# Unread products on TensorE in its waits, ahead of four kinds of stages of an attention and expert kernel

### Which function is being tuned?

```
x: (4, 1024, 128)
h   = layernorm(x) * norm_w + norm_b                      # layer 1: attention over channels, one head
w   = softmax(einsum("ncq,nck->nqk", q, k * scale))       #   128 x 128 for each sequence
out = einsum("nqk,nck->ncq", w, v) @ proj_w.T + proj_b + x
h   = gelu(rmsnorm(x) @ ternary(w_up).T)                  # layer 2: 128 -> 512 -> 128
out = rmsnorm(h) @ ternary(w_down).T
q,k = rope(x @ Wq.T + bq), rope(x @ Wk.T + bk)            # layer 3: 16 heads of 8, 1024 tokens
out = softmax(q k.T * scale) @ v @ Wo.T + bo
for each of 4 groups of tokens:                           # layer 4: 24 experts, top 2, capacity limited
    combine, dispatch = top2_dispatch(x, Wg, C)
    h   = relu(layer_norm(experts_1(x)))                  #   128 -> 512, combined, normalised
    out = experts_2(h)                                    #   512 -> 128, combined
```

### Which lines change?

In four places TensorE computes products whose results nobody reads. They write into PSUM buffers that are free at that time. The first place has one product of 512 columns, the second 16, the third 10, and the heads of the second, third and fourth group of the experts 3 each. In the third place and in the experts, waits come ahead of them, for buffers or inputs that they touch and for the first addition of the group before.

```diff
@@ -655,6 +655,7 @@
                 s_wk = mm(pT[1][0:1, b * P:(b + 1) * P], Gs[:, b, D:D + 1], wks[:], start=True, stop=True)
             s_wk.then_inc(r_mm, 1)
+            mm(pO[1][:], wqs[:], ZT[:, 0:CH], start=True, stop=True)
             pe.wait_ge(r_done, 2)
@@ -777,6 +778,9 @@
                 for j in range(4):
                     tr = nc.tensor.transpose(f_pT[k][:, j * P:(j + 1) * P], R["Z"][:, 4 * k + j, :], ident[:])
                 tr.then_inc(n_mm1, 1)
+                if k == 0:
+                    for i in range(16):
+                        mm(pF[0][:], R["up_t"][:, 0:P], f_ZT[:, 0:CH], start=True, stop=True)
         R["used"] = used
@@ -1094,6 +1098,9 @@
             pe.wait_ge(ok_done, 1)
             mm(pT[0:1, 0:1], ok[:, 1:2], R["ones"][0:ROWS_N, 0:1], start=True, stop=True).then_inc(ok_mm, 1)
+            pe.wait_ge(ab_read, 4 * NCH)
+            for i in range(10):
+                mm(pA[0][:], wab[:, 0, :], transposed(0, CH), start=True, stop=True)
         R["used"] = used
@@ -2184,6 +2191,11 @@
                 if m % NB == 0:
+                    if m:
+                        pe.wait_ge(R["rows_done"], GR)
+                        pe.wait_ge(add_done, TPB * (m - NB) + 1)
+                        for i in range(3):
+                            mm(pM[:], ident[:], W1[:, i, :], start=True, stop=True)
                     for c in range(FC):
                         h_transposes(m, c)
```

### What did one profiled run look like?

How to read it: one execution, slowest core, us unless ns; L and a number is a source line. 1 busy time by engine, 2 the same in 40 slices (tenths; PEclk the granted TensorE clock), 3 DMA queues, 4 the chain that set the end, 5 groups by cost and what they waited for, 6 DMA issues and landing times. The chain is left out here.

```text
span 1139.9 us, 19289 instructions
## 1 busy us (share of the span) xinstructions
PE 919.4 (81%) x6642; PEld 427.6 (38%) x6642; DVE 586.5 (51%) x1983; ACT 776.8 (68%) x1138; POOL 342.8 (30%) x327
## 2 busy tenths in 40 slices
PE   3959878649999999999899999989678679787540
PEld 3745654311122222222222233223556337357540
DVE  7499978640134344444552543335323226586767
ACT  1246665659999999999899998945544434656320
POOL 6322514562000000000000003045855662655623
PEclk9669988778999999999899999989799879898865
DMA  5000003662443121211121112648767444566341
GB/s 166 1 1 1 1 1 74 160 152 90 153 127 90 42 61 43 61 38 52 36 62 44 46 45 58 184 122 234 151 135 208 138 109 133 180 215 168 108 111 53
DMA packets 92667, 109.69 MB, mean 96 GB/s; under 512 B 12189, under 2 KB 66206, under 8 KB 92458
## 3 DMA queue, kind: packets, MB, share of 16 engines
q1 hardware_dynamic: 79060, 78.80, 23.2%
q0 software_dynamic: 11264, 27.80, 10.7%
q10 hardware_dynamic: 2262, 2.06, 0.6%
HBM read 68.90 MB, written 39.71 MB: 95 GB/s over the span
## 5 line engine op out<-in xcount | busy, mean ns | idle before, releaser
L1636 ACT ACTIVATE s_e<-s_ps 128x1024 f32<-128x1024 f32 x512 | 476.8, 1068 | 15.4 <-PE s_ps L1806 14.1
L1819 PE MATMUL s_acc<-s_e,s_v 128*32 128x512 f32 x2048 | 276.2, 612 | 0.7 <-ACT s_e L1636 0.7
L1254 POOL DMA_INDIRECT x_in<-x_tokens,rows_of x72 | 72.2, 1002 | 465.6 <-DVE rows_of L1410 427.2
L1806 PE MATMUL s_ps<-qk 51*128 51x512 bf16 x1024 | 181.6, 390 | 27.0 <-ACT s_e L1636 10.2
L1806 PEld LDWEIGHTS s_ps<-qk 51*128 51x128 bf16 x1024 | 41.2, 93 | 278.5 <-ACT s_e L1636 255.4
L2250 ACT ACTIVATE qk<-e_pn,ln_hid 128x384 f32<-128x384 f32 x96 | 63.1, 665 | 85.7 <-PE e_pn L2139 36.9
L2125 PE MATMUL e_ph<-w,qk 128*32 128x512 f32 x576 | 90.6, 653 | 29.3 <-ACT e_hs L2218 15.3
L2155 PE MATMUL e_py<-w,qk 128*96 128x128 f32 x768 | 108.9, 292 | 0.2 <-issue 0.2
L2155 PEld LDWEIGHTS e_py<-w,qk 128*96 128x96 f32 x768 | 98.3, 179 | 0.0
L1254 POOL DMA_INDIRECT v_all<-h_rows,rows_of x54 | 55.5, 1028 | 78.8 <-DVE e_hs L2297 23.4
L1254 POOL DMA_INDIRECT e_ya<-y_rows,take x64 | 65.7, 1026 | 38.5 <-DMA y_rows<-e_ys 19.3
(11 more groups left out here) (453 smaller groups left out, 1437.5 us busy)
## 6 DMA issues: line engine op xcount, KB each, us to landing
h_rows<-e_hs SPq DMA_DIRECT2D x54, 256.0 KB
w<-in_w SPq DMA_DIRECT2D x10, 768.0 KB, 6.3
qk<-parts_q SPq DMA_DIRECT2D x60, 96.0 KB
qk<-parts_k SPq DMA_DIRECT2D x60, 96.0 KB
h_rows<-x_res SPq DMA_DIRECT2D x16, 256.0 KB
qk<-parts_k SPq DMA_DIRECT2D x60, 64.0 KB
parts_q<-b_parts SPq DMA_DIRECT2D x16, 192.0 KB, 2.8
parts_k<-b_parts SPq DMA_DIRECT2D x16, 192.0 KB, 2.8
```

Source lines behind the costliest of these rows:

```text
L1254: nc.gpsimd.indirect_dma_start(dst, None, rows, bass.IndirectOffsetOnAxis(ap=idx, axis=0), compute_op=op).then_inc(R["landed"][k % FLIGHT] ...
L1636: nc.scalar.activation(E[g % 4][:, 2 * pair:2 * pair + 2, :], pS[BUFFER["score", 2 * g + pair]][:].rearrange("p (a s) -> p a s", a=2), ACT ...
L1806: last = nc.tensor.matmul(pS[BUFFER["score", 2 * g + pair]][:, a * CH:(a + 1) * CH], K[c % 2][rows, pair, j * P:(j + 1) * P], Q[c % 2][row ...
L1819: last = nc.tensor.matmul(acc[hu % 2][32 * h:32 * h + 32, :], V4[c % 2][:, j, h, :], E[g % 4][:, h, :], start=j == 0, stop=j == TB - 1)
```

### How long did it take before?

| | us |
|---|---|
| median of 3 executions | 1143.71 |
| profiled execution | 1141.75 |
| its span | 1139.9 |
| TensorE busy with products | 919.4 (81%) |
| ScalarE busy | 776.8 (68%) |
| VectorE busy | 586.5 (51%) |
| GpSimd busy | 342.8 (30%) |

### What was predicted before the run?

The prediction took TensorE at half clock after a wait, with engines waiting for it, as the bound at the four places. Its terms, -3 + 3 + 2 - 4 = -2 us, gave 1141.5 us against 1143.7, range 1131 to 1151.

### Did it help?

The edit cost 0.86% of the run time.

The changed kernel is slower: 1151.67 us against 1143.03 us in the medians, a ratio of 1.0086 with a 95% interval of 1.0062 to 1.0111. The profiled execution has a span of 1146.1 us against 1139.9 us. The mean granted clock of TensorE rose from 0.903 to 0.913. So the clock rose as it was meant to, at least in part, and the time was still lost.

The account below looks back on a forecast made before the run.

Parts of the forecast that it names:

- four terms: Layer 1 -3 us, end of the first block +3, end of the projections +2, expert heads -4, summed to -2 us.
- the credit of 2 to 3 us: Second block's start: first products at full clock, instead of 2.05 us each, give back 2 to 3 us.
- the room at the second border: End of the projections: a wait of 7.34 us, against ten products taking about 11 us.
- The saving of 4 us in the experts: Three expert heads: removing a half-speed stretch worth about 2 us each, partly taken by later waits, gives -4 us.
- The rival that was named for the slower side: Clock drops in layer 1 and at the heads; both overlong rows pass in full, +4 and +4 us: 1152 us.
- +3 us predicted: End of the first block: 16 products outlast the wait, second block starts some 6 us late, partly given back: +3 us.
- VectorE as the engine that sets the pace: Second block: VectorE sets the pace behind its first products at full clock, so +3 us is carried.
- +2 us predicted: End of the projections: attention starts 3 to 4 us late, full clock then returns 1 or 2 us: +2 us.
- -3 us predicted: Layer 1: one product keeps the clock up, saving about 4 us; -3 us, allowing for the clock staying low.
- The cost was hidden: Expert heads: three products, 2.6 us, precede transposes that wait 3.11 us for ScalarE, hiding most of their cost.

### Why was the prediction wrong?

The main cause of the loss is that two rows of unread products are longer than the waits they stand in, and that they stand at the ends of blocks, where every other engine waits for TensorE. The 16 products took 13.90 us where the wait was 7.44 us and moved the start of the projections by 5.6 us. The ten took 11.85 us where some 5.6 us were free and moved the start of the attention by another 6.2 us. With these two rows alone the kernel took 1.0106 of the time before. With both taken out, and all other unread products kept, it took 0.9994. With both kept but cut to 8 and 3 products, so that they end inside the waits, it took 0.9975 (0.9933 to 1.0016), against 1.0086 (1.0062 to 1.0111) for the whole change.

The prediction summed four terms to -2 us, 1141.5 us (1143.7 less 2 is 1141.7), in a range of 1131 to 1151; measured were 1151.67 us. Two steps failed in the main: the credit of 2 to 3 us for a faster clock behind the 16 products, and the room at the second border, taken as 7.34 us. The saving of 4 us in the experts did not appear either. The rival that was named for the slower side, both overlong rows passing in full to the end at 4 us each for 1152 us, has the right mechanism at the two borders. That its figure is right too is luck: the starts moved by 5.6 and 6.2 us, the attention gave 2.6 us back, and its condition that the clock stays low at the heads of the experts did not hold (it was 1.00 behind the second group's head).

**The 16 products: direction right, +3 us predicted.** The lengths were right: about 14 us against a wait of 7.44 us, a start some 6 us late. The step that failed is that the faster clock behind them would give half of it back at the end. Locally it gave what was predicted: the first product of the projections ran at full clock, 1.10 us instead of 2.05. But the projections as a whole took 73.88 us, and in three kernels without the row 72.8 to 75.1 us. VectorE opens that block with 2.5 us of its own statistics, in either kernel, so its first reading of a product moved only from 3.87 to 2.46 us after TensorE's first product of the block. Its second reading moved from 7.57 to 4.69 us, 2.9 us sooner. The lines of these two readings, from the kernel before and then the changed one:

```profile
175.06 0.75 DVE L993 SCALAR_TENSOR_TENSOR b_ta<-b_pa,b_bab,b_cs 128x512 f32<-128x512 f32 x1 [1.34 <-PE b_pb L1081]
178.76 0.75 DVE L993 SCALAR_TENSOR_TENSOR b_ta<-b_pa,b_bab,b_cs 128x512 f32<-128x512 f32 x1 [0.92 <-PE b_pb L1081]
```

```profile
180.12 0.75 DVE L997 SCALAR_TENSOR_TENSOR b_ta<-b_pa,b_bab,b_cs 128x512 f32<-128x512 f32 x1
182.35 0.74 DVE L997 SCALAR_TENSOR_TENSOR b_ta<-b_pa,b_bab,b_cs 128x512 f32<-128x512 f32 x1
```

The lead did not last: at the third reading it was 1.6 us (11.90 against 10.31 us) and at the fourth 1.1 us (15.12 against 14.03 us). TensorE, ahead as it was, now waited for ScalarE's normalised rows, and its clock fell behind that wait. The transposes of these rows, before and then after the change, and the window of the changed kernel that follows (its length, busy time of TensorE's products, weight loads, VectorE, ScalarE and GpSimd, the clock, the DMA share and GB/s):

```profile
180.59 0.66 PE L1061 MATMUL b_pt<-ident,b_z 128*128 128x128 f32 x4 [0.22 <-ACT b_z L900]
```

```profile
186.37 1.11 PE L1065 MATMUL b_pt<-ident,b_z 128*128 128x128 f32 x4 [2.43 <-ACT b_z L904]
...
186.00:188.00 2.00, 1.63 (x8) 1.63 (x9) 1.90 (x14) 1.88 (x4) 0.00 (x0) 0.51 0.00 0
```

The clock fell at this place in all three kernels with the 16 products (0.51, 0.50 and 0.50 in these 2 us). It stayed at 1.00 in the kernel before, and also in the one with eight products, where the wait was as long (2.44 us); why it fell in the one case and not in the other is open. I had named VectorE as the engine that sets the pace, and then carried a gain of the block's first microseconds to its end all the same. With the 16 products alone added, the kernel took 1.0048 of the time before (1.0021 to 1.0076), some 5.5 us more.

**The ten products: +2 us predicted.** The length of 11 us was nearly right (11.85), but the start of the attention came 6.2 us late and not 3 to 4. I compared the row with the idle time of TensorE, 7.34 us, as if its end were the start of the next block. The block begins some time after the last engine has left the one before: in the changed kernel the unread products end at 263.51 us and the scores start at 265.27 us, 1.76 us later. That time at the border is part of the 7.34 us, so the room was some 5.6 us. The kernel before says the same: from the end of its last product (246.49 us) to the end of SyncE's last issue of stores (252.06 us) it is 5.57 us. A row of three products, 5.49 us long, fitted into it, and the scores began no later after the last product that is read (7.49 against 7.53 us). The gain behind the row was a little larger than predicted: the attention took 490.03 us instead of 492.63. That is a net +3.6 us in the traces; with the ten products alone added, the kernel took 1.0058 of the time before (1.0010 to 1.0106), an interval that holds 3.6 us as well as more.

**Layer 1: -3 us predicted, -2.0 measured.** The first transposes of layer 2 begin at 81.33, 80.94 and 80.83 us in three kernels with the product, and at 82.59 to 83.44 us in four without it; the means are 2.0 us apart. The clock did not stay up, which the prediction had allowed for: the stretch from 41 to 60 us, at clock 0.56 before, is still at 0.55. The clock only fell 2 us later: the first product wholly at half clock starts at 43.01 instead of 41.14 us, and more of the small products were done by then. The gain does not show in the time of the whole kernel: layer 2 behind it took 77.6 to 80.6 us in these seven kernels, with no change to its own code.

**The heads of the experts: -4 us predicted, no gain found.** The cost was hidden, as predicted: from the head of the second group to the end of ScalarE's wait behind it, that is to the second transposes, it was 3.98 us before (884.18 to 888.16) and 3.97 us with the three products ahead, with those of the experts and of layer 1 alone (880.70 to 884.67). The clock also stayed up. In that kernel the stretch from the head to the next first products ran at clock 1.00 and took 10.9 us, where the kernel before took 14.8 us at 0.77. Windows of the kernel before, then of that one, with the columns as above:

```profile
884.10:898.90 14.80, 9.68 (x64) 9.08 (x61) 5.69 (x12) 10.27 (x25) 10.94 (x11) 0.77 0.56 179
```

```profile
880.60:891.50 10.90, 9.98 (x70) 7.50 (x67) 5.90 (x12) 9.98 (x24) 8.05 (x8) 1.00 0.62 203
```

But these 4 us are not shown to come from the products. The same stretch took 11.9 us at clock 0.86 in the kernel with the products at the two borders alone, and 11.6 us at 0.85 in the one with the 16 alone, both without products at the heads. With them it took 12.9 us in the kernel with the shortened rows, 16.1 us where only the heads had products, and 26.4 us in the whole change. The window of the last, and the waits in it, in which ScalarE waited for something outside the engines, and TensorE for ScalarE:

```profile
893.20:919.60 26.40, 11.71 (x70) 8.88 (x67) 6.07 (x13) 10.53 (x26) 17.20 (x18) 0.75 0.44 129
...
918.21 0.67 ACT L2262 ACTIVATE qk<-e_pn,ln_hid 128x384 f32<-128x384 f32 x1 [8.57 <-remote]
...
918.93 0.90 PE L2146 MATMUL e_pn<-ident,x_res 128*128 128x128 f32 x3 [7.24 <-ACT qk L2262]
```

These waits vary from trace to trace. From the last exponential to the end it is 390.8, 397.1, 394.5 and 404.7 us in four kernels with the products at the heads and 393.4, 395.5 and 398.2 us in three without. With the products at the heads alone (the trace of 404.7 us) the time was 1.0036 of that before (0.9985 to 1.0086). A gain of more than 0.15% is excluded; whether they cost a little is open. That the gathers are what ScalarE waits for is argued from the code, not shown.

That unread products cost through power or a lower clock elsewhere is excluded as the main cause: with products in all the same places, but 8 and 3 in the two rows, the time was at most 1.0016 of that before.

On the clock itself the Trainium skill, TensorE: Matmul & The Clock Gate, section "What's actually happening", says that "the default state is throttled, and activity releases the throttle". The traces agree: in the changed kernel the row of ten starts at clock 0.50 and is at full clock from about 257.6 us, after 6 us of nothing but unread products. The same section says that the number of products at half clock varies from run to run for one kernel; here the mean clock over the first 6 us of the projections was 0.51, 0.68 and 0.77 in three kernels that share that code, and the projections took 75.1, 73.6 and 72.8 us.

### What carries over to other kernels?

Count the room for unread work up to the moment at which the last other engine leaves the block, not up to TensorE's next instruction (5.6 and not 7.34 us here), and keep the row shorter than that: what is longer starts the next block late on every engine, and the clock paid back at most 2.6 of 6.2 us here. A faster clock moves the next reader only until another engine holds it up, so follow the reader over several of its steps before giving a credit (VectorE was 2.9 us ahead at its second reading and 1.1 us at its fourth). Compare a stretch over several kernels that share its code before a difference is called a gain: one of 14.8 us without the products looked 4 us worse than one of 10.9 us with them, and two others without them took 11.6 and 11.9 us.

### What did the runs show of the hardware that I had not expected?

Half of the row of unread products was spent on raising the clock. Windows of the changed kernel over the ten products and the start of the attention, columns as in the windows above:

```profile
251.60:253.60 2.00, 2.00 (x5) 0.94 (x6) 0.15 (x1) 0.64 (x1) 0.00 (x0) 0.50 0.87 202
253.60:255.60 2.00, 2.00 (x4) 0.95 (x3) 0.00 (x0) 0.00 (x0) 0.00 (x0) 0.50 0.87 198
255.60:257.60 2.00, 2.00 (x3) 0.68 (x2) 0.00 (x0) 0.00 (x0) 0.00 (x0) 0.50 0.69 182
257.60:260.00 2.40, 2.40 (x7) 1.03 (x6) 0.00 (x0) 0.00 (x0) 0.00 (x0) 0.97 0.03 7
...
263.60:266.00 2.40, 0.72 (x6) 0.25 (x6) 0.00 (x0) 1.58 (x2) 2.17 (x6) 1.00 0.05 17
266.00:268.00 2.00, 0.79 (x6) 0.19 (x4) 0.55 (x2) 2.00 (x3) 1.41 (x7) 0.99 0.27 67
268.00:270.00 2.00, 2.00 (x12) 0.32 (x12) 0.00 (x0) 2.00 (x3) 0.74 (x4) 0.50 0.67 177
```

About half of the row ran at 1.2 GHz, and the other half at 2.4 GHz. Even so, the attention that followed fell back to half clock at 268 us, after a stretch in which TensorE was busy for 0.72 of 2.40 us and 0.79 of 2.00 us. With three products instead of ten, all of the row ran at half clock (0.50), and the attention took 492.63 us, no less than before. So the row that was short enough to cost nothing at this border also bought nothing.
